# Last group of a fused Mamba and feed-forward kernel: biases by TensorE in PSUM, half of the decays by DMA, and another order of the work

### What is the reference?

```python
# Mamba, per batch and head
dA = jnp.exp(dt * A)
h = h * dA_t[:, :, None, None] + jnp.einsum('bh,bhp,bn->bhpn', dt_t, x_t, B_t)
y = jnp.einsum('bhpn,bn->bhp', h, C_t)
...
y = y * silu(z)
y = y * jax.lax.rsqrt(jnp.mean(y * y, axis=-1, keepdims=True) + EPS) * norm_w
x = x + y @ out_proj_w.T
...
# feed-forward on e, the conditioned x
def bitlinear(x, w, b):
    xq = act_quant(rmsnorm(x))     # round(x * 127 / max|x|) * max|x| / 127, per token
    wq = weight_quant(w)           # three levels
    return jnp.einsum('bsd,fd->bsf', xq, wq) + b
h = bitlinear(e, w1, b1)           # 128 -> 512
h = jax.nn.gelu(h, approximate=False)
x = x + bitlinear(h, w2, b2)       # 512 -> 128
```

### What does the change do?

In the last group, the second pair's decays go by DMA instead of by TensorE, into the half of `dA_bc` that the scans read; the first pair's stay products. The output of group f - 1, f's rounding and f's first products move behind the last group's scans and gates. The last group's first feed-forward product gets its bias in PSUM: TensorE adds diag(1/scale) times the bias rows, and ScalarE's gelu reads PSUM and applies the scale, so VectorE's `scale_h` falls away for that group and `inverse_scales` (reciprocals and diagonals) comes in. GpSimd computes the roots of both pairs before their scales, and adds the output bias (`add_b2`) later. The products that only keep TensorE busy are 9 and 3, where they were 6 and 12.

```diff
@@ -71,7 +71,7 @@
             return ctx.enter_context(nc.semaphore(name))
         bank = [ctx.enter_context(nc.psum_tensor(f"bank{i}", [P, 512], f32)) for i in range(8)]
-        dA_dram = nc.dram_tensor("dA_dram", [NG - 1, GR * L], f32).ap()
+        dA_dram = nc.dram_tensor("dA_dram", [NG, GR * L], f32).ap()
         x_tok = sb("x_tok", [P, B, DM])
         x_hi = sb("x_hi", [P, B * L], f16)
@@ -206,6 +206,10 @@
         uw_rows = sb("uw_rows", [96, P], bf16)
+        q_diag = xD[:, 0, :].rearrange("p (b t) -> p b t", t=P)
+        iqk = sb("iqk", [P, GB])
         in_tap = [xD[:, k // 2, k % 2 * BC:(k % 2 + 1) * BC].rearrange("p (c d) -> p c d", d=DM) for k in range(KW)]
         h_buf = sb("h_buf", [P, GB, F])
...
@@ -286,7 +290,7 @@
             return bank[4 + p if g == LAST else 5 - p]
         def decay_bank(b):
-            return bank[(3, 2, 6, 3)[b]]
+            return bank[(3, 2)[b]]
         def as_f32(g, k):
@@ -360,6 +364,17 @@
                 sp.dma_start(dA_bc[:, :, :].rearrange("p b n -> p (b n)"),
                              dA_dram[g, :].partition_broadcast(P)).then_inc(s["dA_in"], 16)
+            def spread_last_pair():
+                rows_of = slice(2 * NH, GR)
+                sp.wait_ge(s["dA_row_ready"], NG)
+                sp.dma_start(dA_dram[LAST, :].rearrange("(r t) -> r t", t=L)[rows_of, :], dA_row[rows_of, :])\
+                    .then_inc(s["dA_out"], 16)
+                sp.wait_ge(s["dA_out"], 16 * NG)
+                sp.wait_ge(s["scan_done"], LAST * GB)
+                sp.dma_start(dA_bc[:, 2:, :].rearrange("p b n -> p (b n)"),
+                             dA_dram[LAST, 2 * NH * L:].partition_broadcast(P)).then_inc(s["dA_in"], 16)
             def send(g, p=None):
                 sp.wait_ge(s["y_out_ready"], done(g, p))
                 at = batches(p)
@@ -370,6 +385,7 @@
                 spread_decays(g)
                 if g >= 2:
                     send(g - 2)
+            spread_last_pair()
             send(LAST - 2)
             send(LAST - 1)
             for p in range(GP):
@@ -479,13 +495,15 @@
                                    b2_sb[:, :].unsqueeze(1).broadcast_to([P, GB, DM]), ALU.add)\
                     .then_inc(s["res_b2_ready"], 1)
-            def quant_power(g, k, p=None):
+            def quant_root(g, k, p=None):
                 pool.wait_ge(s[f"ssq{k + 1}"], g * GB + batches(p).stop)
                 order.link(pool.tensor_scalar(ms[:, g % 2, k, span(p)], ssq[:, g % 2, k, span(p)], EPS * (DM, F)[k], None,
                                               ALU.add))
                 pool.tensor_tensor(rr[:, g % 2, k, span(p)], ms[:, g % 2, k, span(p)], minus_half[:, span(p)], ALU.pow)\
                     .then_inc(s[f"rr{k + 1}"], 1)
+            def quant_scale(g, k, p=None):
                 pool.wait_ge(s[f"rr{k + 1}"], done(g, p) if k == 0 or g == LAST else g + 1)
                 pool.wait_ge(s[f"amax{k + 1}"], done(g, p) if k == 0 else g * GB + batches(p).stop)
@@ -493,6 +511,10 @@
                                               ALU.mult))
                 pool.tensor_scalar(qk[:, g % 2, k, span(p)], qs[:, g % 2, k, span(p)], 1e-5 / math.sqrt((DM, F)[k]),
                                    wmean_root[:, k:k + 1], ALU.max, ALU.mult).then_inc(s[f"qk{k + 1}"], 1)
+            def quant_power(g, k, p=None):
+                quant_root(g, k, p)
+                quant_scale(g, k, p)
             pool.wait_ge(s["bias_in"], 16 * 6)
@@ -526,11 +548,12 @@
             f, m = LAST - 1, LAST
             norm_power(m, 0)
             norm_power(m, 1)
-            quant_power(m, 0, 0)
-            quant_power(m, 0, 1)
-            pool.wait_ge(s["h_psum"], m * GB + 1)
+            quant_root(m, 0, 0)
+            quant_root(m, 0, 1)
+            quant_scale(m, 0, 0)
+            quant_scale(m, 0, 1)
+            quant_power(f, 1)
             add_b2(m)
-            quant_power(f, 1)
             quant_power(m, 1, 0)
             quant_power(m, 1, 1)
@@ -707,6 +730,14 @@
                 else:
                     act.activation(q1_T[:, over(p, L)], bank[p][:, 0:2 * L], ACT.Copy, bias=-MAGIC)\
                         .then_inc(s["q1T_ready"], 1)
+            def last_gelu(b):
+                act.wait_ge(s["h_psum"], LAST * GB + b + 1)
+                act.wait_ge(s["qk1"], done(LAST, b // 2))
+                act.wait_ge(s["scan_done"], LAST * GB)
+                act.activation(h_of(LAST)[:, b, :], ffn_bank(LAST, b)[:, :], ACT.Gelu, scale=qk[:, LAST % 2, 0, b:b + 1])\
+                    .then_inc(s["h_act_ready"], 1)
             def gelu(g, b):
                 act.wait_ge(s["h_pre_ready"], g * GB + b + 1)
@@ -844,31 +875,31 @@
             x_times_dt(m, 1)
             silu_z(m, 1)
             silu_z(m, 0)
-            copy_q1_T(f)
             act.preload_act_table_set("gelu_and_others")
             squares(m, 0)
-            gelu(f, 0)
             squares(m, 1)
-            gelu(f, 1)
             mean_square(m, 0)
-            gelu(f, 2)
-            gelu(f, 3)
             mean_square(m, 1)
-            squares_2(f, 0)
+            copy_q1_T(f)
             copy_r_T(m, 0)
-            copy_r_T(m, 1)
             copy_e(m, 0)
             squares_1(m, 0)
+            copy_r_T(m, 1)
+            gelu(f, 0)
             copy_e(m, 1)
             squares_1(m, 1)
+            gelu(f, 1)
+            gelu(f, 2)
+            squares_2(f, 0)
+            copy_q1_T(m, 0)
             squares_2(f, 1)
-            copy_q1_T(m, 0)
+            copy_q1_T(m, 1)
+            gelu(f, 3)
             squares_2(f, 2)
-            copy_q1_T(m, 1)
             squares_2(f, 3)
             for p in range(GP):
                 for b in batches(p):
-                    gelu(m, b)
+                    last_gelu(b)
                 for b in batches(p):
                     squares_2(m, b)
             for b in range(GB):
@@ -1144,7 +1175,7 @@
                     dve.wait_ge(s["consts"], 2)
                     if g:
                         dve.wait_ge(s["y_psum"], g * GB)
-                if g == LAST:
+                if g == LAST and b < 2:
                     dve.wait_ge(s["dA_psum"], b + 1)
                     decays = decay_bank(b)[:, :]
                 else:
@@ -1244,6 +1275,13 @@
                     dve.wait_ge(s["q2_ready"], g * GB)
                 v.scalar_tensor_tensor(out=h_of(g)[:, b, :], in0=ffn_bank(g, b)[:, :], scalar=qk[:, g % 2, 0, b:b + 1],
                                        in1=b1_sb[:, :], op0=ALU.mult, op1=ALU.add).then_inc(s["h_pre_ready"], 1)
+            def inverse_scales(p):
+                dve.wait_ge(s["qk1"], done(LAST, p))
+                link(v.reciprocal(iqk[:, span(p)], qk[:, LAST % 2, 0, span(p)]))
+                for b in batches(p):
+                    v.tensor_scalar(q_diag[:, b, :], ident[:, :], iqk[:, b:b + 1], None, ALU.mult)\
+                        .then_inc(s["q_diag_ready"], 1)
             def largest_2(g, b):
                 dve.wait_ge(s["h_act_ready"], g * GB + b + 1)
@@ -1376,10 +1414,8 @@
             f, m = LAST - 1, LAST
             conv_x(m, 1)
-            output(f - 1)
+            decay_rows(m)
             conv_x(m, 0)
-            scales_in(f, 0)
-            round_1(f)
             scan(m, 0)
             scan(m, 1)
             x_times_dt(m, 0)
@@ -1390,30 +1426,29 @@
             mix(m, 2)
             mix(m, 3)
             gate_y(m, 0)
+            output(f - 1)
+            gate_y(m, 1)
+            scales_in(f, 0)
+            round_1(f)
+            add_residual(m, 0)
             scale_h(f, 0)
-            gate_y(m, 1)
+            add_residual(m, 1)
             scale_h(f, 1)
-            scale_h(f, 2)
-            scale_h(f, 3)
-            largest_2(f, 0)
-            add_residual(m, 0)
-            largest_2(f, 1)
-            add_residual(m, 1)
-            largest_2(f, 2)
             largest_1(m, 0)
             inverses(m, 0, 0)
+            scale_h(f, 2)
             largest_1(m, 1)
             inverses(m, 0, 1)
             scales_in(m, 0, 0)
             round_1(m, 0)
             scales_in(m, 0, 1)
             round_1(m, 1)
-            largest_2(f, 3)
+            scale_h(f, 3)
+            inverse_scales(0)
+            inverse_scales(1)
+            for b in range(GB):
+                largest_2(f, b)
             inverses(f, 1)
-            scale_h(m, 0)
-            scale_h(m, 1)
-            scale_h(m, 2)
-            scale_h(m, 3)
             scales_in(f, 1)
             for b in range(GB):
                 round_2(f, b)
@@ -1433,10 +1468,10 @@
         def _(pe):
             mm, tr = pe.matmul, pe.transpose
-            def keep_busy(n, w, moving):
+            def keep_busy(n, w, moving, to=0):
                 for _ in range(n):
-                    mm(bank[0][:, :], w, moving, start=True, stop=True)
+                    mm(bank[to][:, :], w, moving, start=True, stop=True)
             idle = q2_T[:, 0, 0:P], q2_T[:, 0, :]
```

(61 more changed lines are left out.)

### Where does the old version spend its time?

One profiled execution on the slowest core, in us unless ns is written; L12 is line 12 of the kernel. 1 busy time (PEld: TensorE's weight loads), 2 busy tenths in 40 slices (PEclk: granted clock), 3 DMA queues, 4 the chain that ended last, 5 costly groups with the idle time before them and its releaser, 6 DMA issues.

```text
span 210.1 us, 5109 instructions
## 1 busy us (share of the span) xinstructions
PE 190.0 (90%) x1705; PEld 147.6 (70%) x1709; DVE 158.0 (75%) x399; ACT 147.9 (70%) x367; POOL 64.2 (31%) x118
## 2 busy tenths in 40 slices
PE   7798999899969997998999999999997999975763
PEld 3457999458859973488899844888996587852452
DVE  0889973473897315969999569599987799977993
ACT  2587696779926288799964768999536858675951
POOL 6703608943000223430133134302150230128440
PEclk9999999999999999999999999999999999998899
DMA  6997100005000000050000000700000010000003
GB/s 159 350 270 203 33 5 3 0 2 203 0 0 3 0 3 0 3 204 0 0 3 3 0 3 6 245 5 2 3 0 3 0 50 3 2 0 2 0 3 100
DMA packets 10248, 9.84 MB, mean 47 GB/s; under 512 B 2018, under 2 KB 8400, under 8 KB 9840
## 3 DMA queue, kind: packets, MB, share of 16 engines
q1 hardware_dynamic: 9564, 9.36, 14.1%
q0 software_dynamic: 80, 0.14, 0.2%
q10 hardware_dynamic: 580, 0.02, 0.2%
HBM read 8.44 MB, written 1.07 MB: 45 GB/s over the span
## 4 chain that ended last, share of the span: by engine, by line
PE 63%; ACT 13%; DVE 11%; issue 6%; POOL 1%; DVEq 0%; ACTq 0%; POOLq 0%
PE bank L1543 12%; PE bank L1472 6%; PE bank L1474 4%; PE bank L1473 4%; PE bank L1666 4%; PE bank L1496 4%; PE bank L1677 3%; PE bank L1619 3%; PE bank L1618 3%; PE bank L1617 3%; ACT h_buf L713 2%; PE bank L1587 2%; PE bank L1724 2%; PE bank L1782 2%; PE bank L1687 1%
## 5 line engine op out<-in xcount | busy, mean ns | idle before, releaser
L592 ACT ACTIVATE hid<-bank,slot_bias 128x128 f32<-128x128 f32 x128 | 36.0, 375 | 14.6 <-PE bank L1474 14.3
L1543 PE MATMUL bank<-down,hid 128*128 x256 | 35.1, 281 | 0.2 <-issue 0.2
L1543 PEld LDWEIGHTS bank<-down,hid 128*128 128x128 f32 x256 | 31.0, 192 | 0.6 <-issue 0.5
L1472 PE MATMUL bank<-x_hi,up_hi 128*128 128x128 f16 (+1 forms) x144 | 30.1, 239 | 1.3 <-ACT hid L592 0.9
L1474 PE MATMUL bank<-x_hi,up_lo 128*128 128x128 f16 (+1 forms) x144 | 29.8, 237 | 0.0
L1473 PE MATMUL bank<-x_lo,up_hi 128*128 128x128 f16 (+1 forms) x144 | 29.8, 237 | 0.0
L1472 PEld LDWEIGHTS bank<-x_hi,up_hi 128*128 (+1 forms) x144 | 14.2, 99 | 4.9 <-issue 3.1
L473 POOL TENSOR_TENSOR y_r<-y_ms,minus_half 128x4 f32<-128x4 f32 (+1 forms) x5 | 5.3, 1058 | 39.1 <-DVE y_ms L1188 24.8
L1153 DVE TENSOR_TENSOR_SCAN mixer<-dA_bc,ident 128x512 f32<-128x512 f32 x12 | 14.4, 1245 | 3.2 <-DMA dA_bc<-dA_dram 3.2
L1123 DVE SCALAR_TENSOR_TENSOR xbc<-bank,conv_w_sb,xbc 128x508 f32<-128x508 f32 (+2 forms) x24 | 16.2, 726 | 0.5 <-ACT xbc L647 0.5
L485 POOL TENSOR_SCALAR ms<-ssq 128x4 f32<-128x4 f32 (+1 forms) x10 | 2.9, 286 | 42.8 <-ACT h_sq L720 21.6
(11 more groups left out here) (283 smaller groups left out, 480.4 us busy)
## 6 DMA issues: line engine op xcount, KB each, us to landing
dA_bc<-dA_dram SPq DMA_DIRECT2D x3, 1024.0 KB, 4.3
x_tok<-in_x SPq DMA_DIRECT2D x4, 256.0 KB, 4.2
up_nat<-in_L_cond_ew SPq DMA_DIRECT2D x2, 512.0 KB, 6.5
out_dram<-y_out SPq DMA_DIRECT2D x3, 256.0 KB, 2.3
w_nat<-in_L_ffn_w SPq DMA_DIRECT2D x2, 256.0 KB, 3.8
in_nat<-in_L_attn_in_proj_w SPq DMA_DIRECT2D x1, 384.0 KB
up_nat<-in_L_cond_sw SPq DMA_DIRECT2D x1, 256.0 KB, 5.5
down<-in_L_cond_sw SPq DMA_DIRECT2D x1, 256.0 KB, 7.4
```

What stands on the lines that cost most here:

```text
L592: ins = act.activation(hid[:, u % 4, at], bank[u % 2][:, at], ACT.Gelu_apprx_tanh, bias=slot_bias[:, b, k, c:c + 1], scale=1.0 / (XS * WS))
L1472: mm(dst, w_hi, m_hi, start=True, stop=False)
L1543: ins = mm(dst, hid[:, u % 4, c * L:(c + 1) * L], down[:, bass.ds(e_at[u] + c * DM, DM)], start=(c == 0), stop=(c == HC - 1))
```

### What were the times without the change?

| what | before |
|---|---|
| median of 3 runs | 212.66 us (212.3 to 213.9) |
| profiled execution | 211.87 us, its span 210.1 us |
| busy: TensorE, VectorE, ScalarE, GpSimd | 190.0, 158.0, 147.9, 64.2 us |
| busy from 170 to 176 us: TensorE, VectorE, ScalarE | 6.00, 5.93, 4.05 of 6.00 us |
| busy from 196 to 198 us: TensorE, VectorE, ScalarE | 2.00, 1.96, 1.91 of 2.00 us |
| mean granted clock of TensorE from 192 to 194 and 194 to 196 us | 0.61 and 0.54 of full speed |
| decays of one group by DMA: to DRAM, and back to all partitions | 1.3 us, and 4.8 us for 1,024 KB (one measured) |

### What was predicted before the run?

The prediction took VectorE as the limit from 165 to 181.5 us, then ScalarE as deciding; its gelu and copies coming 1.4 us earlier gave 212.66 - 1.4 = 211.2 us, range 208.8 to 213.4.

### What happened to the run time?

New time over old: 0.9901, so faster.

The changed kernel takes 211.11 us (median of 20 runs, 209.47 to 212.72); the kernel before, run beside it, takes 212.82 us (20 runs, 211.16 to 214.56). The ratio is 0.9901, with a 95% interval of 0.9876 to 0.9927, without the executions over 1.5% slower than the fastest of their kernel: faster by about 1%. The profiled execution of the changed kernel took 211.33 us, its span is 209.6 us.

The account below looks back on a forecast made before the run.

Parts of the forecast that it names:

- The first half: Last group's scans to GpSimd's second root: scans and second gate about 1 us earlier, second root some 2.3 us earlier.
- VectorE is the limit from 165 to 181.5 us: During the last group's scans and gates, VectorE sets the pace; work taken from its queue starts scans about 1 us earlier.
- The second half: Last group's feed-forward: f's interleaved work takes back part of the gain; last gelu and f's transpose copies come 1.4 us earlier.
- ScalarE decides: From the last group's gelu to f's transpose copies, ScalarE's queue sets the time; both come about 1.4 us earlier.
- From there to the end the order is the same, so the end moves by 1.4 us.: After ScalarE's copies of f's transposes, unchanged order carries the gain through: 212.66 - 1.4 = 211.2 us.
- The way to the other side: Four bias products at half TensorE clock cost about 3.5 us more, ending near 214 us; slower by over 1%: chance 0.19.

### Why was the prediction right, and what it missed?

The forecast was 211.2 us, 1.4 us less than before; measured are 211.11 us beside 212.82 us, 1.71 us less. The forecast's sum, 212.66 - 1.4, is 211.26, and it started from a median of three runs, 0.16 us under that of twenty. So part of the agreement within 0.1 us is chance; the steps are judged one by one.

**The main cause.** The last group's own chain (scans, gates, residual, rounding) now runs ahead of the work of the group before it (f), and VectorE, relieved of the last group's four scalings, keeps up with ScalarE behind it. The last rounding begins 1.97 us earlier, the last gelus 1.47 us, f's last products 1.41 us. At full TensorE clock this reaches the end whole: with filling products in TensorE's gaps, the kernel before took 211.45 us and the changed one 209.58 us, and from the start of the last group's silus (the table load) to the last output 40.21 and 38.81 us, 1.40 us apart. The rest of the 1.87 us between the medians lies ahead of that stretch or differs from one execution, or from one of the two chips, to the next.

**The first half: about 1 us at the scans and the second gate, 2.3 us at the second root.** Measured: 1.03, 1.09 and 1.98 us. The decays by DMA landed 3.8 us after their issue, about 1.5 us before the third scan took them. The first scan then waited 1.18 us for TensorE's broadcasts, as had been reckoned. The share of the DMA was not priced by itself. With those decays back on TensorE the kernel took 212.31 us, the second gate came 0.47 us later and the second root 1.10 us: 1.8 us of products had left an engine that otherwise ran from 176 to 184 us without a gap. "VectorE is the limit from 165 to 181.5 us" is thus half of it: TensorE was busy there for 16.34 of 16.50 us, VectorE for 15.77, and the way from the second gate to the root leads through TensorE's queue.

**The second half: f's work takes part of it back, ScalarE decides, 1.4 us stay.** Measured: 1.40 us at ScalarE's copies. That ScalarE decides is true only with the biases in PSUM. With them back on VectorE, the gelu began just as early (26.52 and 26.53 us after the start of the silus), so ScalarE lost nothing; but VectorE's scalings pushed f's rounding back by 1.65 us, f's last products came only 0.15 us earlier than before the change, and with filling products, at full clock, the time was 211.13 us, where the kernel before took 211.45 and the changed one 209.58 us. So order, DMA and biases are not separate gains that add up: without the DMA, or without the biases, the kernel took 212.31 or 212.67 us, within the uncertainty of the kernel before, and at full clock 210.7 to 211.4 us without the DMA. The biases alone, with the twelve filling products behind them gone, made the kernel before slower, 213.99 us. The end follows the later of ScalarE and VectorE, and of the kernels tried only the one with the whole change has both about 1.4 us earlier.

**"From there to the end the order is the same, so the end moves by 1.4 us."** This step held for the order, not for the clock. In the profiled execution TensorE was busy for 0.66 and 1.12 of 2.00 us in the two stretches from 196 to 200 us, and was then granted 0.64 and 0.51 of its clock; f's last products took 1.61 instead of 1.07 us on the chain that ended last, the transposes behind them 1.72 us, and 1.3 of the 1.4 us were gone in that execution. Among the 20 executions of the changed kernel, the seven at a mean clock of about 1.00 took 209.5 to 210.1 us, the seven at 0.991 to 0.996 took 210.3 to 211.6 us, the six at 0.980 to 0.984 took 212.0 to 212.7 us. The kernel before pays as much: fillers alone took it from 212.72 us, measured beside it, to 211.45 us. The clock thus cost both kernels about the same in the median (1.3 and 1.5 us), and the difference came out near the forecast. The forecast had no term for this cost at the end, so that it is nearly equal in both is luck. Where the kernel before loses its 1.3 us no trace shows: in its traced execution, one of the faster ones (211.87 us), the last output begins 40.23 us after the table load, with filling products 40.21 us.

The Trainium skill, "TensorE: Matmul & The Clock Gate", section "What's actually happening", names half clock as the default, which activity releases, and two states, 1.2 and 2.4 GHz. The traces agree: they show both, 1.00 and about 0.5, and the fall behind stretches in which TensorE idled much; with those stretches filled, it stayed at 1.00 in the trace. That idling alone decides is not shown: the traced execution of the kernel before was busy for only 0.54 and 1.11 of 2.00 us from 198 to 202 us and kept full clock.

**The way to the other side.** Named was a fall to half clock on the four bias products. They ran at full clock (1.02 us each, granted 1.00; 0.9 us had been reckoned), with TensorE busy for 1.60, 2.00 and 1.82 of 2.00 us from 190 to 196 us. The fall came 5 us later, behind TensorE's idling among f's transposes. The mechanism was rightly suspected, its place was not. Its price was not added up right either: 3.5 us on 211.2 us make 214.7, not 214.

Not separated: GpSimd's new order of roots and scales was not undone by itself, nor was the new order of the work taken back with the DMA and the biases kept.

### What carries over to other kernels?

When several in-order queues run close together at the end of a kernel, look for the engine that takes over once the limiting one is relieved: here a relief of ScalarE was worth 1.4 us with VectorE relieved too, and 0.15 us without. Read positions against a common event of both traces, since the same work starts some tenths of a microsecond apart from one execution to the next. When work is taken off TensorE or moved within its queue, read the granted clock of every stretch behind it; eleven filling products in the new gaps were worth nearly as much (1.5 us) as the change itself (1.7 us).

### What was not expected of the hardware?

The low clock accounts for most of the spread between executions: 209.47 to 212.72 us without fillers, 209.32 to 210.18 us with them (20 and 6 runs). The same kernel fell to it in some executions and not in others.

A gelu of 128x512 out of PSUM with a scale per partition took 1.25 us for two, where the same from SBUF without the scale took 1.13 us. The Trainium skill, "ScalarE: Activation LUTs", section "What ACT_TABLE_LOAD costs", gives about 93 ns for each operand of one value per partition; here it is about 60 ns each, with the source changed as well.
